# Recurrent attention with a routed expert gate: attention starts with two chunks' shifts, the other chunks' projections and splits move between its steps, and the final test moves behind the last normalisation

## The edit

Chunk 0's values are projected ahead of step 0, and chunk 3's query and key projections, chunk 1's values and chunk 2's and 3's splits run between the steps, with other banks of `ps` for them. The router's product moves from step 0 to step 1, and the later steps of the routing come earlier by one to three steps. Seven products with zeros are added at steps 10 and 11. The synchronisation engine issues the zeroing of `slots_in` ahead of the first group's chunk 3 instead of behind it. At the end the test stands between the last normalisation and the last result.

```diff
-FIRST_WINDOW_AT = {1: 4, 2: 5, 4: 6, 5: 7}
-FIRST_SHIFT_AT = {3: 2, 6: 3}
-LAST_PARTS = 0
-KEYS_AT = {2: 2, 5: 3}
-VALUES_AT = {4: 2, 7: 3}
-LOGITS_STEP = 0
-KEY_BLOCKS_STEP = 10
+FIRST_WINDOW_AT = {3: 4, 4: 5, 7: 6, 8: 7}
+FIRST_SHIFT_AT = {6: 2, 10: 3}
+FIRST_PARTS_AT = {0: 2, 3: 3}
+SECOND_PARTS_AT = {1: 2, 4: 3}
+LAST_PROJECTION = 2
+KEYS_AT = {2: 1, 5: 2, 7: 3}
+VALUES_AT = {4: 1, 6: 2, 8: 3}
+VALUES_BY = {8: 2, 12: 3, 24: 4}
+LOGITS_STEP = 1
+ZEROS_AT = {10: 3, 11: 4}
+KEY_BLOCKS_STEP = 12
...
-MAX_STEP, INDEX_STEP, CHOICE_STEP, EXP_STEP, COUNT_STEP = 4, 6, 8, 9, 9
-START_STEP, SLOT_STEP, ROW_STEP, FETCH_STEP = 12, 13, 15, 17
+MAX_STEP, INDEX_STEP, CHOICE_STEP, EXP_STEP, COUNT_STEP = 4, 5, 7, 8, 8
+START_STEP, SLOT_STEP, ROW_STEP, FETCH_STEP = 9, 10, 13, 15
...
+        safe_ps = ps[0:1, 4, 0:P]
...
         def v_bank(c):
-            return ps[:, (0, 1, 4, 5)[c], :]
+            return ps[:, (2, 4, 5, 4)[c], :]
+
+        def qk_bank(c, side):
+            return ps[:, (4 if c else 2) + side, :]
+
+        def queries_keys(c):
+            nc.tensor.wait_ge(xT_ready, c + 1)
+            for side in range(2):
+                if c >= 2:
+                    nc.tensor.wait_ge(rest_ready[side], c)
+                nc.tensor.matmul(qk_bank(c, side), w_sb[:, side, :], xnT[:, c * CH:(c + 1) * CH],
+                                 start=True, stop=True).then_inc(qk_in_psum, 1)
 
         def pe_values(c):
-            nc.tensor.wait_ge(xT_ready, C)
-            if c >= 2:
-                nc.tensor.wait_ge(rest_ready[c % 2], C)
+            if c:
+                for side in range(2):
+                    nc.tensor.wait_ge(rest_ready[side], C)
+            if c == 3:
+                nc.tensor.wait_ge(v_ready, 2)
+            if c == 0:
+                nc.tensor.wait_ge(rest_ready[0], 1)
             nc.tensor.wait_ge(xT_keys_ready, c + 1)
             for t in range(QC):
                 tok = (QC * c + t) * P
                                         start=True, stop=True)
             last.then_inc(v_in_psum, 1)
...
+        def zero_products(to, count):
+            for _ in range(count):
+                last = nc.tensor.matmul(to, zero_half[:, 0:P], zero_half[:, 0:CH], start=True, stop=True)
+            return last
...
+            nc.tensor.wait_ge(xT_ready, C)
...
                 pe_window(att, 0, FIRST_WINDOW_AT[at], USE["window", 0, FIRST_WINDOW_AT[at]])
             if at in FIRST_SHIFT_AT:
                 pe_first_shift(FIRST_SHIFT_AT[at])
+            if at == LAST_PROJECTION:
+                queries_keys(C - 1)
+            if at in ZEROS_AT:
+                nc.tensor.wait_ge(v_ready, C)
+                zero_products(up_ps, ZEROS_AT[at])
...
-                if g == 0 and u in FIRST_STEP[2:]:
-                    nc.tensor.wait_ge(v_ready, FIRST_STEP.index(u) + 1)
+                if at in VALUES_BY:
+                    nc.tensor.wait_ge(v_ready, VALUES_BY[at])
...
             pe_to_o(s, c, USE["to_o", c], USE["out_turn", G - 1, c])
+            nc.tensor.wait_ge(safe_sums_ready, 1)
+            nc.tensor.wait_ge(hidden_ready, LOOP_TILES)
+            nc.tensor.transpose(safe_ps, safe_sum[:, :], ident_sb[:, :]).then_inc(safe_sums_turned, 1)
...
 
-            if at == LAST_PARTS:
-                first_parts(C - 1)
-            if at == LAST_PARTS + 1:
-                second_parts(C - 1)
+            if at in FIRST_PARTS_AT:
+                first_parts(FIRST_PARTS_AT[at])
+            if at in SECOND_PARTS_AT:
...
 
-        def dve_first_shift(steps, c):
+        def dve_first_neg(c):
 
             uses = USE["first_shift", c]
             nc.vector.wait_ge(att["misc_free"], PRIME + uses)
             nc.vector.tensor_scalar(neg_max[:, c * GH * QC:(c + 1) * GH * QC],
                                     row_max[:, c, :, :].rearrange("p h t -> p (h t)"), -1.0, None, ALU.mult
                                     ).then_inc(first_neg_ready, 1)
+
+        def dve_first_copy(steps, c):
+
+            uses = USE["first_shift", c]
             nc.vector.wait_ge(att["misc_ready"], uses + 1)
             steps.did(nc.vector.tensor_copy(first_shift_p[c][:, :], misc_ps[0:GH * QC, 0:P]))
...
             if at in FIRST_SHIFT_AT:
-                dve_first_shift(steps, FIRST_SHIFT_AT[at])
+                dve_first_neg(FIRST_SHIFT_AT[at])
+                dve_first_copy(steps, FIRST_SHIFT_AT[at])
             dve_route(at, steps)
...
             sync.dma_start(bias_dram, bias_rows).then_inc(bias_rows_out, 16)
             sync.wait_ge(bias_rows_out, 16)
             sync_bias(0)
-            for c in range(C):
+            def first_group(c):
                 sync.wait_ge(parts_ready[0], c + 1)
                 parts_to(0, c, 0, 0, PARTS, q_out[c])
                 sync.wait_ge(second_ready[1], c + 1)
                 parts_to(0, c, PARTS, PARTS, PARTS, k_out[c])
                 sync.wait_ge(k_out[c], 16 * 2)
                 aug_k(nc.sync, first_k_in[c], 0, 0, c)
-            sync.wait_ge(bias_in, 16)
-            sync_bias(1)
+
+            for c in range(C - 1):
+                first_group(c)
             sync.wait_ge(zeros_set, 1)
             runs = slots_in.rearrange("(p r) d -> p (r d)", p=P)
             for i in range(4):
                 sync.dma_start(runs[:, i * ZERO_RUN:(i + 1) * ZERO_RUN], zeros).then_inc(slots_zeroed, 16)
+            first_group(C - 1)
+            sync.wait_ge(bias_in, 16)
+            sync_bias(1)
             group_to(1)
             for at in range(G * NS):
                 sync_between(at)
...
                 aug_q(pool, first_q_in[c], 0, 0, c)
+                if c == C - 1:
+                    for to in range(C):
+                        pool.wait_ge(first_ready[0], to + 1)
+                        nc.gpsimd.tensor_copy(q_hi[:, to, :], qk_part[to][0][:, 0, :]).then_inc(q_hi_ready, 1)
                 first_shift_dma(pool, c)
-            for c in range(C):
-                pool.wait_ge(first_ready[0], c + 1)
-                nc.gpsimd.tensor_copy(q_hi[:, c, :], qk_part[c][0][:, 0, :]).then_inc(q_hi_ready, 1)
             pool.wait_ge(slots_zeroed, 16 * 4)
...
             pe.wait_ge(key_blocks_ready, 1)
             first_windows(0)
             turn(2)
+            pe_values(0)
             pe_first_shift(0)
             queries_keys(2)
             turn(3)
             first_windows(1)
-            pe_values(0)
             pe_first_shift(1)
-            pe_values(1)
-            queries_keys(3)
-            pe.wait_ge(v_ready, 2)
+            pe.wait_ge(xT_ready, C)
+            pe.wait_ge(v_ready, 1)
             pe.wait_ge(aug_ones_in, 32)
             pe.wait_ge(consts_in, 16 * CONSTS)
             pe_attention(att)
-            pe.wait_ge(safe_sums_ready, 1)
-            pe.wait_ge(att["misc_free"], PRIME + USE["safe"])
-            nc.tensor.transpose(misc_ps[0:1, 0:P], safe_sum[:, :], ident_sb[:, :]).then_inc(safe_sums_turned, 1)
             with pe.If(redo_needed(pe)):
                 with pe.Fori(0, G) as g:
                     pe_maxima(exact, g, 0)
...
             second_parts(0, (1,))
             act_xn(2)
             first_parts(1)
+            keys_order(0)
+            second_parts(1)
             turned_tokens(2)
-            second_parts(1)
             act_xn(3)
-            first_parts(2)
+            act.wait_ge(v_ones_set, 1)
+            act_values(0)
             turned_tokens(3)
             act.wait_ge(xT_ready, C)
-            second_parts(2)
-            keys_order(0)
-            act.wait_ge(v_ones_set, 1)
-            act_values(0)
-            keys_order(1)
-            act_values(1)
             for at in range(G * NS):
                 g, u = divmod(at, NS)
                 act_step(att, g, u, at % P_BUFS, u - P_BUFS + 1)
...
             dve_rest(1)
             for w in range(2):
                 dve_window(att, steps, 0, w, USE["window", 0, w])
-            dve_third(1)
-            dve_first_shift(steps, 0)
-            dve_rest(2)
+            dve_first_neg(0)
+            dve_third(1, (0,))
+            dve_first_copy(steps, 0)
+            dve_third(1, (1,))
             for w in range(2, 4):
                 dve_window(att, steps, 0, w, USE["window", 0, w])
-            dve_third(2)
-            dve_first_shift(steps, 1)
+            dve_first_neg(1)
+            dve_first_copy(steps, 1)
             for at in range(G * NS):
                 g, u = divmod(at, NS)
                 dve_bias(att, g, g * GH, u)
...
             c = ORDER[-1]
             dve_out_copy(att, G - 1, c)
             dve_out_norm(att, steps, (G - 1) * GH, c, USE["out_turn", G - 1, c])
-            dve_result(att, steps, C - 1, c, USE["project", c])
+            dve.wait_ge(att["misc_free"], PRIME + USE["out_turn", G - 1, c] + 1)
             dve_safe(steps, c)
             steps.wait()
             nc.vector.tensor_reduce(safe_sum[:, :], safe_sums[:, :], AX.X, ALU.min).then_inc(safe_sums_ready, 1)
             dve.wait_ge(safe_sums_turned, 1)
```

(35 more changed lines are left out.)

## The program it belongs to

```python
def reference(x, ...):                       # x: 1 x 2048 x 128
    xn = layernorm(x)
    # attention: 16 heads of 8 dims, causal, T5 relative-position bias on the scores
    q, k, v = (xn @ W.T + b for W, b in (Wq, Wk, Wv))
    sim = einsum(q, k) + bias[rel_pos_bucket] * SCALE + causal
    s = (softmax(sim) @ v) @ Wo.T + bo
    # mixture of experts: 16 experts, top 2 of softmax(router logits), renormalised
    for e in experts:
        y = (silu(xn @ w1[e].T) * (xn @ w3[e].T)) @ w2[e].T
        out += coeff[e] * (layernorm(y) * ln_g[e] + ln_b[e])
    return x + s * silu(out)
```

## The kernel as it stood

| | |
|---|---|
| median of 3 runs | 484.13 us (482.9 to 484.18) |
| profiled execution, its own time | 483.09 us |
| span in the profile | 481.2 us |
| busy: TensorE, ScalarE, VectorE, GpSimd | 423.7, 315.6, 288.0, 115.0 us |
| granted TensorE clock, mean | 0.925 of full speed |
| granted clock in 42 to 50, 50 to 58, 58 to 76, 76 to 110 us | 0.69, 0.57, 1.00, 0.75 |

### Profiler output for the unedited kernel

One profiled execution on the slowest core, in us unless ns is written; L12 is line 12 of the kernel. 1 busy time (PEld: TensorE's weight loads), 2 busy tenths in 40 slices (PEclk: granted clock), 3 DMA queues, 4 the chain that ended last, 5 costly groups with the idle time before them and its releaser, 6 DMA issues.

```text
span 481.2 us, 8419 instructions
## 1 busy us (share of the span) xinstructions
PE 423.7 (88%) x2863; PEld 185.7 (39%) x2863; DVE 288.0 (60%) x955; ACT 315.6 (66%) x427; POOL 115.0 (24%) x191
## 2 busy tenths in 40 slices
PE   7479888998399999999999999999999988898971
PEld 3245332122144455554544545554554521122420
DVE  5735577554063767686674868776664875677222
ACT  2644666577177677777668676776777677887740
POOL 4310020777201111111111111111111127770000
PEclk9866797599599999999999999999999999999995
DMA  5440779741204487443335496444343101120101
GB/s 150 128 119 7 256 226 261 211 159 50 65 3 125 150 238 215 129 137 129 117 108 165 150 255 193 132 128 141 87 137 103 56 20 52 50 55 12 44 23 29
DMA packets 38469, 57.96 MB, mean 120 GB/s; under 512 B 5330, under 2 KB 28306, under 8 KB 38418
## 3 DMA queue, kind: packets, MB, share of 16 engines
q1 hardware_dynamic: 35088, 51.75, 35.9%
q0 software_dynamic: 2624, 5.40, 3.7%
q10 hardware_dynamic: 708, 0.21, 0.2%
HBM read 43.61 MB, written 13.66 MB: 119 GB/s over the span
## 4 chain that ended last, share of the span: by engine, by line
PE 58%; DVE 12%; ACT 12%; POOL 8%; issue 5%; DMA 3%; DVEq 0%; POOLq 0%; ACTq 0%
PE ps L471 19%; PE ps L484 18%; ACT work L653 9%; PE ps L523 9%; POOL slots_in L1300 6%; DVE ps L790 4%; PE ps L533 3%; PE ps L1351 1%; PE ps L548 1%; PE ps L457 1%; PE ps L513 1%; DVE o_sb L765 1%; PE ps L504 1%; PE ps L556 1%; DVE row_max L735 1%
## 5 line engine op out<-in xcount | busy, mean ns | idle before, releaser
L653 ACT ACTIVATE work<-ps 128x1024 f32<-128x1024 f32 (+3 forms) x320 | 272.0, 895 | 116.8 <-DVE ps L790 73.2
L484 PE MATMUL ps<-aug 73*128 73x512 bf16 (+3 forms) x640 | 161.4, 364 | 15.9 <-ACT work L653 14.4
L471 PE MATMUL ps<-work,v_aug 128*9 128x512 f32 (+3 forms) x1280 | 153.5, 553 | 0.4 <-ACT work L653 0.4
L484 PEld LDWEIGHTS ps<-aug 73*128 73x128 bf16 x640 | 44.8, 99 | 185.0 <-ACT work L653 146.4
L790 DVE TENSOR_TENSOR ps<-ps,bias_pm 128x256 f32<-128x256 f32 (+1 forms) x304 | 95.1, 377 | 33.0 <-PE ps L484 32.3
L1168 POOL TENSOR_SCALAR y_eps<-y_mv 128x1 f32<-128x1 f32 x48 | 10.6, 222 | 219.3 <-DVE y_mv L808 219.3
L523 PE MATMUL ps<-work 128*128 128x128 f32 x384 | 51.0, 276 | 0.0
L523 PEld LDWEIGHTS ps<-work 128*128 128x128 f32 x384 | 48.4, 192 | 4.2 <-issue 1.2
L1300 POOL DMA_INDIRECT slots_in<-xn,slot_i x32 | 31.1, 971 | 27.8 <-DVE slot_i L965 18.3
L796 DVE SCALAR_TENSOR_TENSOR work<-work,ps 128x256 f32<-128x256 f32 x48 | 20.1, 418 | 28.5 <-ACT work L709 28.5
L735 DVE TENSOR_REDUCE row_max<-ps 128x8 f32<-128x512 f32 x32 | 22.1, 690 | 23.0 <-PE ps L433 22.7
(11 more groups left out here) (126 smaller groups left out, 316.2 us busy)
## 6 DMA issues: line engine op xcount, KB each, us to landing
work<-in_experts SPq DMA_DIRECT2D x48, 512.0 KB, 3.4
aug<-parts_dram SPq DMA_DIRECT2D x28, 288.0 KB
slots_in<-bias_pm SPq DMA_DIRECT2D x4, 768.0 KB, 10.0
work<-slots_in SPq DMA_DIRECT2D x12, 256.0 KB, 2.9
slots_out<-work SPq DMA_DIRECT2D x48, 64.0 KB, 1.6
parts_dram<-work SPq DMA_DIRECT2D x12, 192.0 KB, 5.5
bias_pm<-bias_dram SPq DMA_DIRECT2D x4, 512.0 KB, 7.2
aug<-parts_dram POOLq DMA_DIRECT2D x4, 288.0 KB, 4.0
```

The lines of the kernel that those rows point to most:

```text
L471: last = nc.tensor.matmul(out_ps[h * COLS:h * COLS + VW, col:CH], v[:, j, h, :], prob[buf][:, h, 0:n], start=(u in FIRST_STEP), stop=(u in ...
L484: nc.tensor.matmul(pair_ps[pair][:, i, 0:n], aug[b][0:ROWS, 1, j // QC, h, j % QC * P:(j % QC + 1) * P], aug[b][0:ROWS, 0, c, h, CH - n:CH ...
L653: nc.scalar.activation(prob[buf][:, 2 * pair:2 * pair + 2, 0:n], pair_ps[pair][:, :, 0:n], ACT.Exp).then_inc(s["probs_ready"], 1)
```

## On the chip

Faster: a run takes 1.6% less time than it did.

The changed kernel takes 476.34 us (473.24 to 478.59) against 483.98 us before, a ratio of 0.984 with a 95% interval of 0.9808 to 0.9872: 7.7 us less. The profiled execution took 478.59 us with a span of 476.7 us.

A forecast was written before the change was run, and what follows sets the result against it. The prediction held that routing, not TensorE, sets the time around the change. Gains of 6.5 us (scatter), about 1.3 us (test) and about 1 us (clock) summed to 8.8 us: 475.3 us, from 469.0 to 481.5.

The forecast's parts named there:

- The step on the end: End of the program: the test, which finished 1.6 us after the last result was sent, gives about 1.3 us moved ahead.
- The step on the routing: Ahead of the first turn: attention about 6 us earlier, slot numbers at step 10, first scatter near 77 us, 6.5 us earlier.
- the prediction's 8.8 us: Whole kernel: the summed gain from the earlier scatter, the moved test and a shorter idle, giving 475.3 us.
- the term of the scatter: First of the 32 indirect DMAs: starts near 77 us instead of 83.36, a gain of 6.5 us.
- The smaller term: TensorE ahead of the first turn of expert tokens: a shorter idle may spare about 1 us at the lower clock.
- everything behind the first turn follow at an unchanged pace: Behind the first turn: the end gains what the slots gain, up to 8.86 us plus any earlier arrival of TensorE.

## Afterwards

### Why the time was right and its two parts were not

**The main cause of the gain is the test's move.** In the kernel before, the flag that every engine reads at the end was known at 473.96 us, 1.6 us after the last result was sent, and the program ended at 481.2 us. From the start of VectorE's products in the last normalisation to the program's end took 15.3 us. With the test behind that normalisation it took 9.45 us, 5.8 us less. With only the test moved, the kernel took 478.45 us instead of 483.8, 5.7 us less (ratio 0.9883, 0.9848 to 0.9918). That is most of the 7.7 us that the whole change brought (476.34 against 483.98 us, ratio 0.984, 0.9808 to 0.9872). In four traces with the test early this stretch took 9.4 to 9.6 us, in four with the test behind the last result 14.8 to 15.5. Taken out of the changed kernel again, the move cost less in time, 0.6 us (476.93 us, in a separate comparison) and 3.7 us (479.26 against 475.6 us, side by side). There, too, the stretch was 5.6 and 6.0 us longer, but the first turn came 3.2 and 5.0 us earlier; that this start differs is not explained (below).

**The step on the end failed in its size: 1.3 us predicted, 5.7 us measured.** The prediction gave the test's move 1.3 us. It took the distance between the sending of the last result and the test's last instruction, 1.6 us, for what the test costs. That treats the end of the program as if it came a fixed time after whichever is later. But more stands behind the flag than behind the result. The last result lands 2.3 us after it is issued at 472.26 us, so at 474.6 us it was home, while the engines were still reading the flag and branching on it; the synchronisation engine then waited 5.9 us for TensorE's sequencer, as the waits of its queue show. The span ended 7.2 to 7.4 us behind the test in all eight traces, wherever the test stood. With the test moved, the wait for TensorE's sequencer fell to 1.2 us, behind 2.0 us of the result's transfer: it still ended last, so the flag and not the last result still set the end, 4.6 us behind the sending of that result. The rows for this were in the profile of before: the 7.2 us of span behind the last busy instruction.

What the engines do in those 7.2 us has no busy rows. The transfers in the last 12 us of the kernel before (DMA view: queue, kind, packets, MB, share of 16 engines) name one thing:

```profile
q1 hardware_dynamic: 528, 0.26, 7.5%
q8 instruction: 2, 0.03, 1.4%
q14 instruction: 6, 0.05, 1.4%
```

Eight packets of instructions are fetched there, one of them ahead of the flag, at 470 to 472 us, and seven behind it, from 475 us on. By the Trainium skill, "Runtime: NRT & Kernel Launch", section "Instruction fetch mechanics", a taken branch whose target isn't in the window of fetched instructions waits for a DMA fetch. The trace agrees in that seven packets move behind the flag, where the branch stands. No run here parts the fetch from the reading of the flag and the joining of the engines.

**The step on the routing failed in its size too: 6.5 us predicted for the first scatter, 3.0 us measured, 1.6 us in a second trace.** The prediction let attention start 6 us earlier and moved the slot numbers, which the first scatter waits for, from step 13 of attention to step 10. That attention would start earlier was right, and it started 9.6 us earlier, not 6. That the scatter would gain from step 10 instead of step 13 was wrong in mechanism. With the routing's operations put back to the old steps and attention still early, the slot numbers were known at 79.00 us, against 79.26 with the earlier steps. With the earlier steps alone the kernel took 483.89 us against 483.8, no gain that shows (ratio 0.9963, 0.9915 to 1.0011), and the slots came 1.1 us earlier. The routing's operations are a chain on VectorE, and steps with more of them in between take longer: with the earlier steps alone, step 10 came 4.4 us later, its key blocks at 78.34 us instead of 73.97. There the operations for the first slots, 2.3 us on VectorE, stood between one step's additions to the scores and the next, and ScalarE waited 2.10 us for those additions instead of 1.08. The prediction took the time of step 10 from the kernel before, where these operations stood behind that step. With the old steps and the early start, attention reached the first turn so early that TensorE idled 13.35 us there instead of 1.91, helped by a granted clock of 1.00 between 54 us and the slot numbers, 0.71 in the changed kernel; the time was about the same (476.72 us, beside 476.34 and 475.6 of the changed kernel).

**The head start was lost ahead of the routing.** The router's product before (timeline: the product on TensorE and its reading on VectorE):

```profile
37.98 4.87 PE L556 MATMUL ps<-router_sb,xnT 128*128 128x16 f32 x32
...
42.88 0.42 DVE L1014 TENSOR_TENSOR routing<-ps,row_sb 128x256 f32<-128x256 f32 x1 [0.60 <-PE ps L556]
```

After:

```profile
31.36 6.85 PE L581 MATMUL ps<-router_sb,xnT 128*128 128x16 f32 x32
...
38.25 0.42 DVE L1052 TENSOR_TENSOR routing<-ps,row_sb 128x256 f32<-128x256 f32 x1 [1.49 <-PE ps L581]
```

Of 9.6 us of head start, 4.6 are left when the logits are read. The product now follows step 0 and the scores of step 1, and it runs at TensorE's lower clock, 6.85 instead of 4.87 us (granted clock 0.52 between 30 and 42 us, 0.64 before). From there to the slot numbers it takes 41.0 us, 39.4 before, which leaves 3.0. What the start is worth at the first turn is 2.2 and 1.0 us in the two traces of the changed kernel, against 128.05 us before. So the prediction's 8.8 us were nearly met by 7.7 through luck: the term of the scatter was too high by 3.5 to 5 us and that of the test too low by 4.4, and neither error has to do with the other.

**Not settled: how much the early start is worth by itself.** With the test put back, the kernel with the early start was 5.8 and 6.1 us faster than before, and its first turn came at 122.68 and 122.02 us, 5.4 and 6.0 us earlier; with the test early as well, the same code reached it at 125.83 and 127.04 us. At the start of attention the gap was 1.6 us in the first pair of traces and 3.5 in the second, at the first turn 3.2 and 5.0. In the first pair it begins with chunk 2's projections, the same four products on TensorE (timeline), in the changed kernel:

```profile
20.96 3.20 PE L553 MATMUL ps<-xnT,w_sb 128*128 128x512 f32 x4
```

and with the test put back, in its second trace (1.88 us in the first too):

```profile
20.56 1.88 PE L554 MATMUL ps<-xnT,w_sb 128*128 128x512 f32 x4
```

3.20 us at the lower clock for part of it (granted clock 0.55 to 0.60 between 20 and 24 us) against 1.88 at the higher (1.00). In the second trace of the changed kernel these products took 2.72 us and began 2.6 us later already. Between 18 and 26 us the granted clock stayed at 1.00 in both traces with the test put back and fell, to 0.50 to 0.55 at the lowest, in all three with the test and the start early, one of them with the routing's old steps; why, no run shows. The parts therefore do not add up: 5.7 and 5.8 us are 11.5 together, against 7.7 us in one comparison and 10.0 in another.

**The smaller term, 1 us from a shorter idle at the lower clock, did not show.** The prediction gave no row for it. The idle ahead of the first turn shrank from 8.86 to 1.91 us, but from the first turn to the second it took 21.66 us, 21.90 before. The seven products with zeros, which stand ahead of that, were not tried by themselves.

**A gain at the first turn is not kept in every execution.** The prediction let everything behind the first turn follow at an unchanged pace. But the changed kernel's 2.2 us at the first turn had become 0 at the last turn. TensorE idled 2.5 us in all ahead of three products with expert weights like this one (timeline, after; the row names no releaser):

```profile
189.05 1.13 PE L527 MATMUL ps<-work 128*128 128x128 f32 x8 [1.27 <-issue]
```

The weights' transfers took up to 9.1 us to land in this trace, and up to 7.2 us before, where TensorE did not idle ahead of such products. Over eight traces the longest landing was 7.2 and 7.6 us in the two without such idle times and 8.0 to 10.0 us in the others, the kernel with only the test moved among them. That the weights are the cause is read from this; it was not tried by itself.

### What to carry to other kernels

A flag that every engine branches on belongs as early as its inputs allow: what stands behind it, here 7.2 us without one busy row, is compared with what stands behind the last result's sending, and the later of the two ends the program. Here the flag remained the later one even after its move, with as little as 3.9 us behind the sending in one trace; whether a still earlier flag gains more was not tried. Before moving the steps of a dependent chain between other work, ask whether the chain itself or the step numbers hold it up; here undoing the numbers cost nothing that shows (476.72 against 476.34 us). When the parts of a change are summed, a total that fits does not show that the terms do.

### What the runs showed of the hardware that was not expected

TensorE's granted clock differs between executions of the same code at the same place. The first product of scores behind the mixing of chunk 0's expert outputs, before (timeline):

```profile
409.25 0.61 PE L484 MATMUL ps<-aug 73*128 73x512 bf16 x2 [1.59 <-ACT work L653]
410.16 0.60 PE L484 MATMUL ps<-aug 73*128 73x512 bf16 x2 [0.31 <-ACT work L653]
```

and after:

```profile
409.33 1.95 PE L488 MATMUL ps<-aug 73*128 73x512 bf16 x4 [1.62 <-ACT work L687]
```

The same four products take 0.61 and 0.60 us a pair, or 1.95 us together at the lower clock. In the stretch from 410 to 420 us the granted clock was 0.69 and 0.83 in two executions of the changed kernel, 1.00 and 0.85 in two with the test put back, 0.66 with the test moved alone, and 1.00 before. From the first turn to the last normalisation the two executions with the test put back took 336.6 and 341.6 us. This 5.0 us between executions of one kernel, nearly as much as either part of the change, goes with the lower clock and the idle ahead of weights in the longer one; that these two are all of it was not tried.
